# Down products of 13 units as three rounded products, and two transposes in the gate bank

### What does this kernel compute?

```python
xn = _layernorm(x)                                  # x: (32, 256, 128)
q, k, v = (xn @ W.T + b for W, b in ...)            # rope on q and k
attn = softmax(q @ k.T / sqrt(8)); a = (attn @ v) @ Wo.T + bo
gate_vals = silu(einsum('th,eih->tei', tokens, gate_w))
up_vals = einsum('th,eih->tei', tokens, up_w)
hidden_vals = gate_vals * up_vals                   # 32 experts, width 64
expert_out = einsum('tei,ehi->teh', hidden_vals, down_w)
mixed = (sel * topk_w[:, :, None]).sum(1)           # 4 of 32 experts a token
x = x + a + mixed + shared                          # shared: one expert of width 128
```

### What was edited?

The down products of units 19 to 31 (pairs 3 to 15 of the second half of the tokens) become three fp32r products of split operands. ScalarE writes the rounded part and GpSimd the rest, of 13 blocks of down weights (in four pieces, in steps 21 to 24, into the halves of K4 and Q4 that the first two sequences have left) and of each unit's weighted hidden rows (into three slots made of qk1, qk2 and wa, which are no longer read). These down products come two steps later than they did, or at the end one or two. The transposes of the second half's token weights go from step 12 in MB to step 13 in GB, at the step's start; those of the first sequence's attention output stay in step 15, but go from its end in MB to its start in GB.

```diff
-TURN_WEIGHTS = 1, 12
+TURN_WEIGHTS = 1, 13
...
+PARTED = 19, 31
+PARTED_SLOTS = 3
+PART_LAG = 2
+PART_DOWN = {21: (3, 3), 22: (4, 7), 23: (8, 11), 24: (12, 15)}
...
-        d = max(unit_step[m] + 2, s + 1, WEIGH_FROM + 1, *down_step[-1:])
+        part_step.append(s + 1 if parted[m] else NONE)
+        d = max(unit_step[m] + 2, s + 1 + PART_LAG * parted[m], WEIGH_FROM + 1, *down_step[-1:])
...
+    GATE_USES = [(s, use) for s, use in ((TURN_WEIGHTS[1], ("w", 1)), (BACK_STEP[0], ("back", 0))) if s in UNIT_SKIPS]
+    by_gate = {use: n for n, (_, use) in enumerate(GATE_USES)}
+
+    def uses_gate(s):
+
+        return [use for at, use in GATE_USES if at == s]
...
+        c1 = [qk1[:, 0, :], qk1[:, 1, :], wa[:, 0, 0:T]]
+        c2 = [qk2[:, 0, :], qk2[:, 1, :], wa[:, 1, 0:T]]
+        part_of = lambda X, a, b: X[:, a // 4, a % 4 * 128:(b % 4 + 1) * 128]
...
+            def turn_early(use, s, emit):
+
+                units = units_before(s)
+                if units <= SILUS:
+                    wait(pe, t_done, units)
+                else:
+                    pe.wait_ge(a_done, units - SILUS)
+                wait(pe, turn_used, by_gate[use])
+                emit(use[1], GB).then_inc(turn_done, 1)
...
+                if ("back", b) in by_gate:
+                    pe.wait_ge(misc_used, misc["out", GROUPS * (b + 1) - 1] + 1)
...
+                wait(pe, turn_used, sum(1 for at, _ in GATE_USES if at < unit_step[m]))
...
-                pe.matmul(YB[:, :], wd[:, e], chain[:, m % CHAIN, :], start=(m == 0 or m == LAST_OF[0] + 1), stop=(m in LAST_OF)).then_inc(d_done, 1)
+                first_of, last_of = m == 0 or m == LAST_OF[0] + 1, m in LAST_OF
+                if parted[m]:
+                    pe.wait_ge(wd2_done, 1 + sorted(PART_DOWN).index(next(s for s in PART_DOWN if PART_DOWN[s][0] <= e <= PART_DOWN[s][1])))
+                    pe.wait_ge(c2_done, part_rank[m] + 1)
+                    product(YB[:, :], part_of(K4, e, e), part_of(Q4, e, e), c1[part_rank[m] % PARTED_SLOTS],
+                            c2[part_rank[m] % PARTED_SLOTS], start=first_of, stop=last_of).then_inc(d_done, 1)
+                else:
+                    pe.matmul(YB[:, :], wd[:, e], chain[:, m % CHAIN, :], start=first_of, stop=last_of).then_inc(d_done, 1)
...
+                for use in uses_gate(s):
+                    turn_early(use, s, TURNS[use[0]])
...
+            def read_early(use, out, src, func=ACT.Copy, **kw):
+                act.wait_ge(turn_done, by_gate[use] + 1)
+                act.activation(out, src, func, **kw).then_inc(turn_used, 1)
...
+            def round_down(s):
+
+                a, b = PART_DOWN[s]
+                act.wait_ge(s_done, PSTEPS // 2)
+                act.activation(part_of(K4, a, b), wd[:, a:b + 1, :].rearrange("p e c -> p (e c)"), ACT.Copy).then_inc(wd1_done, 1)
+
+            def round_hidden(m):
+
+                act.wait_ge(c_done, routed_rank[m] + 1)
+                if part_rank[m] >= PARTED_SLOTS:
+                    act.wait_ge(d_done, 1 + next(k for k in range(MU) if parted[k] and part_rank[k] == part_rank[m] - PARTED_SLOTS))
+                if part_rank[m] == 0:
+                    for n in range(2):
+                        act.wait_ge(spilled[n], 16 * PARTS)
+                    act.wait_ge(proj_done, 8)
+                act.activation(c1[part_rank[m] % PARTED_SLOTS], chain[:, m % CHAIN, :], ACT.Copy).then_inc(c1_done, 1)
...
+                for m in part_at(s):
+                    round_hidden(m)
...
+                for kind, n in uses_gate(s):
+                    if kind == "w":
+
+                        wait(act, wide_out[n - 1], 32 * n)
+                        read_early((kind, n), wT[:, :], GB[0:E, :])
+                    if kind == "back":
+                        read_early((kind, n), OTn[:, :], GB[:, 0:L], ACT.Identity, bias=bias[:, BV:BV + 1])
...
+                if s in PART_DOWN:
+                    round_down(s)
...
+            def rest_down(s):
+
+                a, b = PART_DOWN[s]
+                pool.wait_ge(wd1_done, 1 + sorted(PART_DOWN).index(s))
+                pool.tensor_tensor(part_of(Q4, a, b), wd[:, a:b + 1, :].rearrange("p e c -> p (e c)"), raw(part_of(K4, a, b)), ALU.subtract).then_inc(wd2_done, 1)
+
+            def rest_hidden(m):
+
+                pool.wait_ge(c1_done, part_rank[m] + 1)
+                pool.tensor_tensor(c2[part_rank[m] % PARTED_SLOTS], chain[:, m % CHAIN, :], raw(c1[part_rank[m] % PARTED_SLOTS]), ALU.subtract).then_inc(c2_done, 1)
...
+                for m in part_at(s):
+                    rest_hidden(m)
+                if s in PART_DOWN:
+                    rest_down(s)
```

More of the change, by code:

```diff
@@ L110, in program @@
     routed_rank = [sum(1 for i, e in ORDER[:m] if e) for m in range(MU)]
+    parted = [PARTED[0] <= m <= PARTED[1] for m in range(MU)]
+    assert all(ORDER[m][0] and 3 <= ORDER[m][1] < KINDS - 1 for m in range(MU) if parted[m])
+    part_rank = [sum(parted[:m]) for m in range(MU)]
+    part_step = []
     weigh_step, down_step = [], []
@@ L151, in uses_last @@
         uses += [("back", b) for b in range(B) if BACK_STEP[b] == s]
+        uses = [use for use in uses if use not in by_gate]
         uses += [("wo", b) for b in range(B) if WO_STEP[b] == s]
@@ L160, in program @@
             misc[use] = len(misc)
-    assert len(misc) == 2 * AU + 2 * B + NT + 1
+    part_at = lambda s: [m for m in range(MU) if part_step[m] == s]
+    assert len(misc) + len(by_gate) == 2 * AU + 2 * B + NT + 1
     unit_at = {s: m for m, s in enumerate(unit_step)}
+    units_before = lambda s: sum(1 for at in unit_step if at < s)
     weighed_at = lambda s: [m for m in range(MU) if weigh_step[m] == s]
@@ L296, in program @@
         misc_used = sem("misc_used")
+        turn_done = sem("turn_done")
+        turn_used = sem("turn_used")
         g_done = sem("g_done")
@@ L302, in program @@
         c_done = sem("c_done")
+        c1_done = sem("c1_done")
+        c2_done = sem("c2_done")
+        wd1_done = sem("wd1_done")
+        wd2_done = sem("wd2_done")
         d_done = sem("d_done")
@@ L365, in keep_weights @@
             def keep_weights(i):
-                sp.wait_ge(misc_used, misc["w", i] + 1)
+                if ("w", i) in by_gate:
+                    sp.wait_ge(turn_used, by_gate["w", i] + 1)
+                else:
+                    sp.wait_ge(misc_used, misc["w", i] + 1)
                 for e in range(2):
@@ L514, in turn, with weights @@
                 emit(use[1]).then_inc(misc_done, 1)
-            def weights(i):
+            def turn_early(use, s, emit):
[6 more added lines that the diff above has]
+                emit(use[1], GB).then_inc(turn_done, 1)
+            def weights(i, to=MB):
                 if i == 0:
@@ L520, in weights @@
                 for a in range(NA):
-                    last = pe.transpose(MB[0:E, a * P:(a + 1) * P], wgt[:, i * NA + a, :], ident)
+                    last = pe.transpose(to[0:E, a * P:(a + 1) * P], wgt[:, i * NA + a, :], ident)
                 return last
@@ L575, in turn_out, with turn_back @@
                 return last
-            def turn_back(b):
+            def turn_back(b, to=MB):
+                if ("back", b) in by_gate:
+                    pe.wait_ge(misc_used, misc["out", GROUPS * (b + 1) - 1] + 1)
                 for q in range(QB):
-                    last = pe.transpose(MB[:, q * P:(q + 1) * P], ON[:, b % 2, q].rearrange("p h d -> p (h d)"), ident)
+                    last = pe.transpose(to[:, q * P:(q + 1) * P], ON[:, b % 2, q].rearrange("p h d -> p (h d)"), ident)
                 return last
@@ L584, in project_out @@
                     pe.wait_ge(wo_in, 16)
+                if ("back", b) in by_gate:
+                    pe.wait_ge(turn_used, by_gate["back", b] + 1)
                 for q in range(QB):
```

### Where does the old version spend its time?

How to read it: one execution, slowest core, us unless ns; L and a number is a source line. 1 busy time by engine, 2 the same in 40 slices (tenths; PEclk the granted TensorE clock), 3 DMA queues, 4 the chain that set the end, 5 groups by cost and what they waited for, 6 DMA issues and landing times.

```text
span 168.7 us, 3486 instructions; the slowest of 8 cores (164.6 to 168.7 us)
## 1 busy us (share of the span) xinstructions
PE 149.9 (89%) x954; PEld 88.2 (52%) x954; DVE 114.6 (68%) x270; ACT 82.2 (49%) x139; POOL 71.4 (42%) x80
## 2 busy tenths in 40 slices
PE   6867989899789987759879999999999999999981
PEld 5655766565435442336345565555656555575531
DVE  0375879876893989864566779686787977544512
ACT  3056798445926432545364555545363435635330
POOL 2104663396999843405063353333523334533300
PEclk9999999999999999995799999999999999999998
DMA  3899500005965798372004124042250704000001
GB/s 88 219 278 321 205 11 2 0 15 132 229 210 135 207 286 221 76 179 69 33 7 126 60 66 125 5 124 71 59 126 2 185 15 117 5 0 2 2 0 62
DMA packets 7878, 17.18 MB, mean 102 GB/s; under 512 B 2020, under 2 KB 2788, under 8 KB 7732
## 3 DMA queue, kind: packets, MB, share of 16 engines
q1 hardware_dynamic: 7428, 16.41, 35.7%
q10 hardware_dynamic: 432, 0.56, 1.2%
HBM read 14.63 MB, written 2.23 MB: 100 GB/s over the span
## 4 chain that ended last, share of the span: by engine, by line
PE 56%; DVE 19%; issue 10%; POOL 5%; DMA 3%; ACT 3%; DVEq 1%; POOLq 0%; ACTq 0%
PE YB L628 14%; PE MB L568 8%; DVE MX L982 5%; PE MSB L548 5%; PE UB L439 4%; PE GB L439 3%; DMA x_all<-x 3%; PE GB L441 3%; PE UB L441 3%; PE UB L440 3%; PE GB L440 3%; PE MB L574 3%; PE MSB L553 2%; POOL chain L841 2%; POOL PT L823 1%
## 5 line engine op out<-in xcount | busy, mean ns | idle before, releaser
L841 POOL TENSOR_TENSOR chain<-chain,WB 128x512 f32<-128x512 f32 x32 | 41.0, 1287 | 44.8 <-DVE chain L1027 44.7
L982 DVE TENSOR_REDUCE MX<-MSB 128x4 fp32r<-128x1024 f32 x32 | 39.0, 1219 | 3.7 <-PE MSB L548 3.7
L730 ACT ACTIVATE PT<-MSB 128x1024 f32<-128x1024 f32 x32 | 32.7, 1023 | 13.0 <-PE MSB L553 9.4
L628 PE MATMUL YB<-chain,wd 128*128 128x512 f32 x68 | 35.7, 614 | 2.2 <-POOL chain L841 2.1
L746 ACT ACTIVATE chain<-GB 128x512 f32<-128x512 f32 x27 | 16.1, 597 | 38.4 <-PE GB L441 38.3
L1017 DVE SCALAR_TENSOR_TENSOR chain<-chain,GB 128x512 f32<-128x512 f32 x27 | 18.5, 687 | 23.3 <-ACT chain L746 22.4
L439 PE MATMUL GB<-xs,wm 128*128 128x512 f32 x34 | 21.3, 626 | 1.3 <-ACT chain L744 0.9
L1027 DVE SCALAR_TENSOR_TENSOR chain<-chain,UB 128x512 f32<-128x512 f32 x27 | 18.6, 688 | 1.9 <-PE UB L441 1.9
L548 PE MATMUL MSB<-K,Q 24*128 24x256 f32 x128 | 16.7, 335 | 3.3 <-DVE MX L982 2.7
L548 PEld LDWEIGHTS MSB<-K,Q 24*128 24x128 f32 x128 | 10.3, 191 | 17.7 <-issue 17.7
L568 PE MATMUL MB<-PT,V 128*9 128x256 f32 x256 | 17.0, 383 | 0.6 <-ACT wT L711 0.6
(11 more groups left out here) (137 smaller groups left out, 207.8 us busy)
## 6 DMA issues: line engine op xcount, KB each, us to landing
WB<-wide SPq DMA_DIRECT2D x32, 256.0 KB, 4.2
stage<-moe_w SPq DMA_DIRECT2D x2, 768.0 KB, 13.9
spill<-qk SPq DMA_DIRECT2D x6, 256.0 KB, 3.8
wd<-moe_w SPq DMA_DIRECT2D x1, 1088.0 KB, 14.7
Q<-NM SPq DMA_DIRECT2D x64, 1.0 KB
K<-spill SPq DMA_DIRECT2D x4, 192.0 KB
Q<-spill SPq DMA_DIRECT2D x4, 192.0 KB
WB<-moe_w SPq DMA_DIRECT2D x1, 640.0 KB, 10.0
```

The source lines that it names most:

```text
L628: pe.matmul(YB[:, :], wd[:, e], chain[:, m % CHAIN, :], start=(m == 0 or m == LAST_OF[0] + 1), stop=(m in LAST_OF)).then_inc(d_done, 1)
L730: act.activation(PT[:, u % 2, hp, :], MSB[:, 2:4, :].rearrange("p e c -> p (e c)"), ACT.Exp, scale=1.0 / float(np.sqrt(np.float32(HD)))).t ...
L841: pool.tensor_tensor(chain[:, m % CHAIN, :], chain[:, m % CHAIN, :], WB[:, wide_slot(m), routed_rank[m] % 2, :], ALU.mult).then_inc(c_done, 1)
L982: v.tensor_reduce(place, MSB[:, 0:2, :].rearrange("p e (q c) -> p e q c", q=QB), AX.X, ALU.max, negate=True).then_inc(mx_used, 1)
```

### What were the times without the change?

| what | value |
|---|---|
| time, median of 3 runs (lowest to highest) | 170.01 us (169.31 to 180.81) |
| profiled execution: its time, and the span of its slowest core (6) | 170.28 us, 168.7 us |
| spans of the 8 cores | 164.6 to 168.7 us |
| granted TensorE clock: core 6; the others | 0.976; 0.975 (core 3, 168.0 us) to 0.998 |
| granted clock in 60 to 80 us, core 6 | 0.88; TensorE busy 15.48 of 20 us |
| 80 to 90 us | 0.90; TensorE busy 8.48 of 10 us |
| 90 to 155 us | 1.00; TensorE busy 64.74 of 65 us |
| same stretch, VectorE, ScalarE, GpSimd busy | 48.22, 32.40, 23.38 us |
| share of the whole span: PE, DVE, ACT, POOL | 89%, 68%, 49%, 42% |

### What did the forecast say?

TensorE, busy without a gap from about 90 us, was taken as the bound there. Terms of -1.8, +0.4, -0.5, -0.8 and -0.4 us summed to -3.1 us, giving 166.9 us, range 164.6 to 169.4 us.

### Faster or slower?

The edit saved 1.3% of the run time.

The changed kernel took 168.68 us in the median of 20 runs (166.48 to 170.47), the kernel before 171.04 us over its 20 (169.31 to 180.92). The ratio is 0.9867, 95% interval 0.9832 to 0.9902: faster by 1.3%, and so within 2%.

The account below looks back on a forecast made before the run.

Parts of the forecast that it names:

- A shorter down product is worth its whole difference: From about 90 us to the end of TensorE's gapless steps: 0.14 us less for each of 13 units, -1.8 us.
- Two steps are left without a down product: +0.4 us: While the lag builds up, VectorE, busy three quarters of the time, may hold TensorE in two steps: +0.4 us.
- The tail: -0.5 us: At the tail the last down product, 0.86 us, runs while ScalarE reads the turned attention output, not ahead of the turn: -0.5 us.
- VectorE's own chain gains 0.8 us: Around 72 us, the token weights' transposes no longer wait for bank MB and attention follows VectorE's maxima sooner: -0.8 us.
- A shorter gap may spare part of the clock's fall: -0.4 us: Behind the gap around 72 us, a shorter gap may spare the slowest core part of its clock's fall: -0.4 us mean.
- The feared way to a slower time: ScalarE's and GpSimd's new work delays 13 steps by about 0.2 us, division wait puts 0.4 us into step 15: about 171 us.

### Why was the prediction right in direction and size, and where its steps failed?

The prediction was 166.9 us, a gain of 3.1 us; measured were 168.68 us and a gain of 2.36 us on the medians. The measured time lies in the range of 164.6 to 169.4 us. Of the 1.8 us between, 1.0 us is the starting point: the sum set out from 170.01 us, a median of three runs, and the kernel before has 171.04 us over twenty. The rest, 0.7 us, is in the terms. It is small for a sum whose largest term failed: of the 1.9 us forecast for the parted products 0.7 us came. That the time still fell within the range is owed to the range's width as well as to the other terms.

**The cause of the gain.** Both halves of the change shorten a core at full clock: from its first row maxima to its end it took 138.1 to 138.3 us before, 136.5 to 137.6 with the bank moves alone, 137.3 to 138.0 with the parted products alone, 136.4 and 136.7 with both. Over all executions but one the mean span of a core, fallen clocks included, went from 167.06 us (166.77 in a second group of seven) to 164.74 us. With the two transposes in the gate bank alone it was 165.97 us (1.1 us less), with the parted products alone 166.39 us (0.7 us less). Neither half alone showed it in the slowest core's time (ratios 0.9982, interval 0.9932 to 1.0031, and 1.0051, 1.0007 to 1.0095); together they did, 0.9867. Why the parted products alone came out at 1.0051 is not explained by the edit, since the half-clock stretches of the profile, at 71 to 74 us, lie ahead of its first changed instruction; its cause stays open.

**"A shorter down product is worth its whole difference": wrong.** The price was right: 0.86 us against three times 0.23 us, 0.16 us less for each product (0.14 forecast). But busy time of TensorE without a gap was taken for a bound by TensorE alone. In every even step late in the kernel a second path of the same length runs beside it: tanh, gating and row maxima, one behind another on ScalarE and VectorE, 3.10 us from scores to scores. These steps took 3.10 us with whole down products and took no less with shorter ones. With the loads of the query stack moved forward, so that nothing else disturbed, the kernel with parted products ended 135.5 us behind its first maxima and the one with whole products 136.1: 0.7 us for 13 products, not the forecast 1.9 us (1.8 less 0.4, and 0.5 at the tail). From the scores of step 26 to those of step 31 five of them won 0.06 us together on the core compared, and 0.30 us where TensorE's queue had no other delay; from step 32, where no maxima are left, each won 0.15 us.

**"Two steps are left without a down product: +0.4 us": mis-sized.** Steps 24 and 25 gave 0.83 us of the 1.72 us that had left TensorE, a loss of 0.9 us. The even one of the two, step 24, gave nothing: the same path holds it. ScalarE's rounding of the down weights, ahead of the tanh, is 0.1 us of that. With the rounding and TensorE's waits for it left out the end came 0.5 us nearer, of which 0.24 us lie in steps 28 and 30, where nothing is rounded; what delays those is open.

**"The tail: -0.5 us": right.** From the last turn of attention output to the end of the last addition the slowest core of the profiled execution took 3.5 us after the change and 3.2 us before, with a product of 0.86 us moved into that stretch: a gain of 0.6 us. The stretch begins with the turn (line 579 before, 622 after) and ends with the last addition (line 1012, 1114). The chain of waits before and after:

```profile
162.93 0.36 PE MB L579 x2
...
165.44 0.69 DVE x_all L1012
```

```profile
162.11 0.22 PE MB L622 x2
162.33 0.87 PE YB L681 x2
...
163.34 0.69 ACT yt L829
164.03 0.14 issue
164.17 0.64 PE GB L637 x4
164.81 0.03 issue
...
164.91 0.69 DVE x_all L1114
```

**"VectorE's own chain gains 0.8 us" around 72 us: right there, and then not kept.** The maxima of step 13 came 0.9 us earlier, those of step 14 1.5 us. By step 16 only 0.7 us was left: attention of the second pair of sequences needs a load of the query stack, which was queued behind the maxima's copies and the token weights' store. The store had come into that place with its transposes, one step later than before, and takes 1.4 us of SyncE's queue, nearly all that had been won; so the load was issued no sooner than before (50.3 us behind the first maxima, 50.2 before). TensorE, arriving early, waited 2.1 us for it. With these loads one step earlier the wait was gone, step 17 came at 57.8 us in place of 59.1 (60.0 before), and the kernel took 166.44 us, ratio 0.9811 (0.9732 to 0.9889).

**"A shorter gap may spare part of the clock's fall: -0.4 us": the gap moved.** In the profiled executions the stretch at half clock began at 62 to 75 us on four of eight cores before, and at 81 to 85 us on six of eight after, behind the new wait, where it cost those cores 1.8 us. With the loads earlier none of eight had it. Whether some of the forecast 0.4 us came all the same isn't shown: over all executions 49% of the cores kept a mean clock of 0.992 or more with the change, and 39% and 54% in two groups before. With the loads earlier it was 88%.

**The feared way to a slower time**, ScalarE's and GpSimd's new work delaying each step by 0.2 us, did not come: in the changed kernel GpSimd still waited 12.7 us between 96 and 163 us, and the odd steps were 0.15 us shorter, as TensorE's work alone would have it.

### What carries over to other kernels?

A busy engine in the chain of waits is not proof that it alone bounds: before a saving is priced, add up the path beside it for each kind of step (here tanh, gating, maxima: 3.1 us, as long as the short steps), for a saving counts only where that path is shorter. The distance from the end of that path to TensorE's next start tells the two apart: 0.36 us in the steps that the path held (up to 0.51 with a delay in TensorE's queue), 0.8 us and more where TensorE's work held. When a wait is removed, look at what the engine will need next and when it lands; a load in a queue shared with stores and small copies keeps its old time, and a step that moves takes the stores that follow it along. A single constant for the load's place was worth 2.2 us of the median here, about as much as the change. On a kernel timed by the slowest of eight cores, count positions from a common event on each core, and look at cores with and without a fallen clock apart; a gain of 0.3 to 1.0 us was plain there and invisible in the median.

### What did the runs show of the hardware that was not expected?

- A wait of 2.1 us on TensorE, after waits of 0.6 to 0.7 us in the steps before, was followed by a stretch at half clock on six of eight cores of the profiled execution; with the wait gone, on none. The other two cores had the same wait (2.18 us on one) and kept the full clock, so the wait makes the fall likely and not certain.
- Issuing small copies is slow: each of SyncE's took 0.54 to 0.68 us of its queue (four of 1 KB, two of 32 KB), so that the six ahead of a load held the queue for 3.6 us.
- The cores reach their first maxima 26.5 to 30.2 us after their first instruction. In five of the eight profiled executions one or two cores had a half-clock stretch already at 10 to 13 us, in the loading phase; in four of these five they were the latest to reach the maxima, and one of them was the slowest core.
